# A changed order of work in two PSUM tensors, and projections converted ahead of the second exponential and the combination

## Chip, cores and metric

One NeuronCore of a Trainium2 chip runs the whole program. The metric is the device time of one execution in microseconds (us); lower is better. An engine is named as in the profile: PE (TensorE, matrix products; PEld its weight loads), DVE (VectorE), ACT (ScalarE), POOL (GpSimd), SP (the queue of SyncE, which issues DMAs).

## What is computed

A block of three layers over x of 8 batches x 1024 rows x 128 columns: an expert layer (routed, 2 of 8 experts), an attention layer, and the expert layer again. The change is in the attention layer. Cut to what matters, for each batch:

```python
xn = rms(x, w_norm_in)
probs = softmax(silu(xn.mean(1) @ router_w1) @ router_w2 + router_b2)   # three shares
p_medium, p_full = probs[:, 1], probs[:, 2]
ssm_out = ema_scan(lambdas, (1 - lambdas) * xn)                          # along the rows
q1, q2, k1, k2, v = xn @ wq1, xn @ wq2, xn @ wk1, xn @ wk2, xn @ wv
ctx = (softmax(q1 @ k1.T * sc) - slr_lam * softmax(q2 @ k2.T * sc)) @ v
mixed = ssm_out + (p_medium + p_full) * (ctx @ slr_wo)
mixed[:, -1:] += p_full * (softmax(xn[:, -1:] @ lm.T / sqrt(d)) @ lm)    # landmarks, last row
out = residual + rms(concat([mixed, xn]) @ mix_w, w_norm_out)
summary = out.mean(1, keepdims=True) @ bus_compress
published = summary @ bus_publish
out = out + 0.1 * (published @ bus_expand)
```

## The kernel before

The program is three phases: the first expert phase (until about 585 us of the span), the attention phase (`attention_phase`, about 585 to 1196 us) and the second expert phase. Nothing of the expert phases changes; the attention phase also prepares the routing of the second one for its first batches (names with `r_`, `fxn`, `flogits`).

The attention phase has one hand-written program for each engine, and semaphores (`sem`) between them; each engine works strictly in the order that is written. The loop runs over 64 tiles `n` of 128 query rows, `b = n // 8` and `t = n % 8`. In iteration n:

- PE makes the scores of tile n+2 (`pe_s`, L1342) for two maps m into `psE` (each half must have been read by the exponential of tile n+1), transposes the combined map of tile n into `psS` (`pe_pt`, L1385), on even t multiplies a pair of tiles by V into `psC` (`pe_pv`, L1403), on odd t makes the mix products of a pair into `psM` (`pe_mix`, L1426 to L1428), and for t of 0 to 5 does one step of the next batch's preparation in `psS` (`pe_step`). `psS` has two banks and serves both the transposes and the steps: `psS_free` says what the transposes wait for after a step.
- ACT copies the transposed map to SBUF (`act_pt`, L1393), makes the two exponentials of tile n+2 (`act_ex`, L1356) with, on odd t, the scaled copy of the mix between them (`act_oc`, L1439), and after them its part of the step (`act_step`).
- DVE makes the reciprocal and ratio of tile n+1 (`dve_ratio`), the two row maxima of tile n+2 (`dve_max`, L1348), the combination of the two maps of tile n+1 (`dve_pc`, L1377 and L1379), the copy of the PV product (`dve_ct`, L1410) on even t or the sum of the mix (`dve_o`, L1446) on odd t, then its part of the step (`dve_step`), and the rest: statistics, normalisation (`dve_o2`), the bus, routing.

The steps of batch b+1, one in each tile of batch b: step 0 turns xn (L1196); ACT makes from each half of the bank xnT (L1242), ema_in (L1244) and xnTh, a rounded copy (L1248), and DVE xnTl, the rest (L1286). Step 1 makes the first router layer, the landmark scores, V and sums of Y; DVE also does the scan (L1296). Steps 2 to 5 make the projections q1, k1, q2, k2: three products for each half (L1227 to L1229), which ACT rounds into `projh` (L1265, the "conversion") and DVE splits into Q or K (L1270). In steps 2 and 3 stand also the second router layer (`r2`, L1214 and L1215, with small DVE operations L1313 to L1321 and an ACT exponential L1260) and the landmark context (`r3`, L1220, added into ssmT at L1327); they use columns of bank 1, so half 1 of the projection waits for `r2_shift` and `r3_done`.

The bus of batch b-1 (mean, compress, publish, expand: products L1480, L1486, L1488, L1492, in t of 4, 5, 6, 7) uses `psM`, and so waits in between for the sums of the mixes (`o_done`). `dve_x` (L1513) adds its result to X in t of 0, and the last mix of a batch waits for that. POOL adds large arrays beside the row maxima: it waits until the scores are ready (`pool_beside`).

Of the kernel before, what the change touches and what calls it, by code (L numbers as in the profile page):

```python
# [990 lines left out]
def attention_phase(nc, persist, T, BATCH, M, RT):  # L991
# [11 lines left out]
    NT = BATCH * TT  # L1003
    PR = TT // 2
    STEPS = 6
    with ExitStack() as ctx:
# [173 lines left out]

        def psS_free(pe, b, step):

            if step == 0:
                pe.wait_ge(xTh_done, 2 * b + 2)
            elif step == 1:
                pe.wait_ge(v_done, b + 1)
                pe.wait_ge(r1_copied, b + 1)
            else:
                pe.wait_ge(proj_done, 8 * b + 2 * (step - 1))

        def pe_step(pe, b, step):
# [6 lines left out]
            elif step == 1:  # L1198
# [10 lines left out]
                i.then_inc(v_ready, 1)  # L1209
            else:  # L1210
                w = step - 2
                if step == 2:
                    pe.wait_ge(r1_done, b + 1)
                    nc.tensor.matmul(psS[:, 1, 0:3], silb[:, :], A["w2"][:, :], start=True, stop=True)  # L1214
                    nc.tensor.matmul(psS[0:NL, 1, 8:9], arow[:, :], A["ones"][0:1, 0:1], start=True,  # L1215
                                     stop=True).then_inc(r2_ready, 1)
                    pe.wait_ge(xTl_done, 2 * b + 2)
                elif step == 3:
                    pe.wait_ge(r2_done, b + 1)
                    nc.tensor.matmul(psS[:, 1, 16:17], A["lm"][:, :], acol[:, :], start=True, stop=True).then_inc(r3_ready, 1)  # L1220
# [10 lines left out]
        def act_step(act, b, step):  # L1231
            if step == 0:
                for h in (0, 1):
                    act.wait_ge(xT_ready, 2 * b + h + 1)
                    if h == 0 and b >= 1:
                        act.wait_ge(r1_ready, b)
                        act.wait_ge(ema_done, b)
                        if b >= 4:
                            act.wait_ge(flogits_ready, min(M.EARLY, b - 3))
                        if b >= 3:  # L1240
# [33 lines left out]
        def dve_step(dve, b, step):  # L1274
# [35 lines left out]
            elif step == 2:  # L1310
# [6 lines left out]
                dve_proj(dve, b, 0, 0)  # L1317
                dve.wait_ge(r2_exp, b + 1)
                link(nc.vector.reciprocal(p3[:, 5:6], p3[:, 3:4]))
                link(nc.vector.tensor_scalar(p3[:, 0:3], p3[:, 0:3], p3[:, 5:6], None, ALU.mult))  # L1320
                nc.vector.tensor_tensor(pl[:, q:q + 1], p3[:, 1:2], p3[:, 2:3], ALU.add).then_inc(r2_done, 1)  # L1321
                dve_proj(dve, b, 0, 1)
            else:
                if step == 3:
                    dve.wait_ge(r3_ready, b + 1)
                    dve.wait_ge(ema_done, b + 1)
                    nc.vector.scalar_tensor_tensor(out=ssmT[:, b % 3, SEQ - 1:SEQ], in0=psS[:, 1, 16:17], scalar=p3[:, 2:3],  # L1327
                                                   in1=ssmT[:, b % 3, SEQ - 1:SEQ], op0=ALU.mult, op1=ALU.add).then_inc(r3_done, 1)
                for h in (0, 1):
                    dve_proj(dve, b, step - 2, h)  # L1330
# [641 lines left out]
```

## Time and profile before

| | |
|---|---|
| runs shown | 1708.51 us median of 3 (1707.14 to 1711.86) |
| the profiled execution's own time | 1701.55 us |
| its span, first to last instruction | 1699.8 us |
| PE busy | 1342.6 us, 79% |
| DVE busy | 1169.1 us, 69% |
| ACT busy | 933.9 us, 55% |
| POOL busy | 754.0 us, 44% |
| mean granted PE clock | 0.888 of full speed |

Busy time is the time in which an engine executes; waiting, branching and issuing are left out. The profile also cuts the span into 40 slices, in which the attention phase is the stretch with little DMA traffic. Rows of the timeline read: start and duration in us, engine, line, operation, what is written <- what is read, shape, how many were put together, and in brackets the idle time of the engine ahead of it with what ended it. A granted clock of 1.00 is 2.4 GHz, of 0.50 is 1.2 GHz.

### The profile page before, as it was taken

The page shows a single profiled execution, that of the slowest core. Times are in us where ns is not written, and L with a number is a line of the kernel's source. Part 1 is how long each engine was busy: PE and PEld are TensorE (multiplying, and loading weights), DVE is VectorE, ACT ScalarE, POOL GpSimd, SP SyncE. Part 2 cuts the span into 40 slices and gives each one's busy share as a digit, 9 for nine tenths or more (in the row PEclk, how much of TensorE's full clock was granted, in tenths as well). Part 3 has the DMA queues.
Part 4 walks back from the last instruction along what each step waited for, and adds up shares of the span by engine and source line. Part 5 has one row for each costly group of instructions (what it writes and reads, how often), then busy time and mean ns, then how long its engine had stood idle before and what let it go on. Part 6 is the DMA issues. An engine that isn't in the chain of part 4 may idle for free. (4 is left out here: it accounts for less than half of the span.)

```text
span 1699.8 us, 22416 instructions
## 1 busy us (share of the span) xinstructions
PE 1342.6 (79%) x6296; PEld 1020.6 (60%) x6296; DVE 1169.1 (69%) x2981; ACT 933.9 (55%) x2000; POOL 754.0 (44%) x712
## 2 busy tenths in 40 slices
PE   2159999899991578888888887887489999999960
PEld 2147777677771455655666565655367777777750
DVE  7858887566662467777688888787367777566632
ACT  3226666576761457557565656554046666676740
POOL 1774777644444122222124444325106777444444
PEclk9999999999996569879787878788789999999985
DMA  9865666766742000000001000000066666766628
GB/s 303 297 214 192 214 207 218 260 219 210 249 155 68 25 25 20 6 26 1 26 1 38 13 13 14 15 12 26 6 243 202 213 220 223 255 232 216 229 71 282
DMA packets 80603, 232.05 MB, mean 137 GB/s; under 512 B 15648, under 2 KB 32864, under 8 KB 69472
## 3 DMA queue, kind: packets, MB, share of 16 engines
q1 hardware_dynamic: 62304, 193.10, 34.4%
q0 software_dynamic: 18176, 37.52, 6.1%
q8 instruction: 51, 0.84, 0.2%
q14 instruction: 72, 0.59, 0.1%
HBM read 171.51 MB, written 59.06 MB: 136 GB/s over the span
## 5 line engine op out<-in xcount | busy, mean ns | idle before, releaser
L620 POOL DMA_INDIRECT ytok<-ffn_ysb,ffn_rowid x312 | 318.5, 1021 | 343.4 <-ACT ffn_ysb L460 271.8
L565 DVE TENSOR_TENSOR ffn_hl<-ffn_h,ffn_hh 128x512 fp32r<-128x512 f32 x312 | 215.8, 692 | 165.8 <-ACT ffn_hh L446 162.5
L446 ACT ACTIVATE ffn_hh<-ffn_h 128x512 fp32r<-128x512 f32 x312 | 197.2, 632 | 230.8 <-DVE ffn_h L560 228.3
L560 DVE TENSOR_TENSOR ffn_h<-ffn_rg,ffn_psU 128x512 f32<-128x512 f32 x312 | 212.8, 682 | 67.8 <-PE ffn_psU L324 51.1
L614 POOL DMA_INDIRECT xsort<-ffn_xnd,r_sidx x192 | 198.7, 1035 | 92.4 <-issue 57.9
L439 ACT ACTIVATE ffn_rg<-ffn_psG 128x512 f32<-128x512 f32 x312 | 184.4, 591 | 62.9 <-PE ffn_psG L324 61.4
L1356 ACT ACTIVATE at_Ex<-at_psE,at_nmax 128x1024 f32<-128x1024 f32 x128 | 142.4, 1114 | 62.4 <-DVE at_nmax L1348 62.3
L1348 DVE TENSOR_REDUCE at_nmax<-at_psE 128x1 f32<-128x1024 f32 x128 | 150.3, 1216 | 4.2 <-PE at_psE L1342 4.2
L1393 ACT ACTIVATE at_PT<-at_psS 128x1024 f32<-128x1024 f32 x64 | 65.5, 1023 | 146.8 <-PE at_psS L1385 146.7
L394 PE MATMUL ffn_psY<-ffn_hh,ffn_W 128*128 128x512 f32 x312 | 129.7, 416 | 16.0 <-ACT ffn_yTs L452 15.7
L322 PE MATMUL ffn_psG<-ffn_xsh,ffn_W 128*128 128x512 f32 x312 | 139.8, 448 | 0.0
L1403 PE MATMUL at_psC<-at_PT,a_V 128*32 128x256 f32 x512 | 133.6, 420 | 0.0
L322 PE MATMUL ffn_psU<-ffn_xsh,ffn_W 128*128 128x512 f32 x312 | 125.0, 400 | 0.0
L323 PE MATMUL ffn_psG<-ffn_xsh,ffn_W 128*128 128x512 f32 x312 | 124.8, 400 | 0.0
L323 PE MATMUL ffn_psU<-ffn_xsh,ffn_W 128*128 128x512 f32 x312 | 124.8, 400 | 0.0
L324 PE MATMUL ffn_psG<-ffn_xsl,ffn_W 128*128 128x512 f32 x312 | 124.4, 399 | 0.0
L324 PE MATMUL ffn_psU<-ffn_xsl,ffn_W 128*128 128x512 f32 x312 | 124.3, 398 | 0.0
L395 PE MATMUL ffn_psY<-ffn_hh,ffn_W 128*128 128x512 f32 x312 | 123.6, 396 | 0.0
L396 PE MATMUL ffn_psY<-ffn_hl,ffn_W 128*128 128x512 f32 x312 | 123.6, 396 | 0.0
L1342 PE MATMUL at_psE<-a_K,a_Q 96*128 96x512 f32 x256 | 96.8, 507 | 26.7 <-DVE a_K L1270 16.3
L1385 PE MATMUL at_psS<-ident,at_Ex 128*128 128x128 f32 x512 | 89.3, 332 | 28.3 <-ACT at_xnTh L1248 18.1
L1385 PEld LDWEIGHTS at_psS<-ident,at_Ex 128*128 128x128 f32 x512 | 77.3, 175 | 47.7 <-ACT at_xnTh L1248 21.5
(278 smaller groups left out, 2815.1 us busy)
## 6 DMA issues: line engine op xcount, KB each, us to landing
ffn_W<-wsplit SPq DMA_DIRECT2D x78, 1024.0 KB, 5.2
ffn_W<-wsplit SPq DMA_DIRECT2D x78, 512.0 KB, 4.1
ffn_xs<-xsort SPq DMA_DIRECT2D x78, 260.0 KB, 3.8
wsplit<-ffn_W SPq DMA_DIRECT2D x8, 1536.0 KB, 7.5
at_yy<-ytok SPq DMA_DIRECT2D x16, 512.0 KB, 4.3
ffn_ysb<-ytok SPq DMA_DIRECT2D x16, 512.0 KB, 7.3
ffn_ysb<-in_weights SPq DMA_DIRECT2D x8, 768.0 KB, 8.1
ytok<-ffn_ysb,ffn_rowid POOLq DMA_INDIRECT x312, 4.1
```

What stands on the lines that cost most here:

```text
L322: nc.tensor.matmul(out, ah, bh, start=True, stop=False)
L323: nc.tensor.matmul(out, al, bh, start=False, stop=False)
L324: return nc.tensor.matmul(out, ah, bl, start=False, stop=True)
L439: nc.scalar.activation(rg[:, n % 2, :], psG[:, n % 2, 0:BLK], ACT.Relu).then_inc(relu_done, 1)
L446: nc.scalar.activation(hh[:, i % 2, f, :], h[:, n % 2, :], ACT.Copy).then_inc(hh_done, 1)
L560: nc.vector.tensor_tensor(h[:, n % 2, :], rg[:, n % 2, :], psU[:, n % 2, 0:BLK], ALU.mult).then_inc(hid_done, 1)
L565: nc.vector.tensor_tensor(hl[:, i % 2, f, :], h[:, n % 2, :], hh[:, i % 2, f, :].bitcast(F32), ALU.subtract).then_inc(hl_done, 1)
L614: pool.indirect_dma_start(xsort, bass.IndirectOffsetOnAxis(ap=sidx[:, t, r:r + 1], axis=0), xnd[:, ring(t), r, :], None).then_inc(scattere ...
L620: pool.indirect_dma_start(ytok, bass.IndirectOffsetOnAxis(ap=rowid[:, i, c:c + 1], axis=0), ysb[:, i % YR, c, :], None).then_inc(sent[i % ...
L1348: nc.vector.tensor_reduce(nmax[:, n % 3, m:m + 1], psE[:, m, :], AX.X, ALU.max, negate=True).then_inc(max_done[m], 1)
L1356: nc.scalar.activation(Ex[:, n % 3, m, :], psE[:, m, :], ACT.Exp, bias=nmax[:, n % 3, m:m + 1], accum_out=esum[:, n % 3, m:m + 1]).then_in ...
L1385: i = nc.tensor.transpose(psS[:, k // 4, tile_cols(k % 4)], Ex[:, n % 3, 1, tile_cols(k)], ident[:, :])
```

## The change

There are eight steps in place of six. Steps 2 to 5 are projections only; r2 becomes step 6 (in t of 6) and r3 step 7 (in t of 7), and the rest of the second router layer (reciprocal, scaling, share) becomes `dve_share`, ahead of the combination in t of 7. In step 0, ACT copies both halves to xnT first, which alone frees the bank; xnTh and ema_in are then made from xnT in SBUF, ema_in in one instruction of 1024 columns. For t of 2 to 5, ACT does the conversion between the two exponentials (and ahead of the scaled copy of the mix), and DVE does the splits ahead of the combination. The bus goes to t of 4, 6, 7 and to t of 0 of the batch after; its products 1 and 2 go into bank 0 of `psS`, where they don't wait for `o_done`.

```diff
         def psS_free(pe, b, step):
             if step == 0:
-                pe.wait_ge(xTh_done, 2 * b + 2)
+                pe.wait_ge(xT_done, 2 * b + 2)
...
+            elif step == 6:
+                pe.wait_ge(r2_shift, b + 1)
+            elif step == 7:
+                pe.wait_ge(r3_done, b + 1)
...
         def pe_step(pe, b, step):
...
+            elif step == 6:
+                pe.wait_ge(r1_done, b + 1)
+                nc.tensor.matmul(psS[:, 1, 0:3], silb[:, :], A["w2"][:, :], start=True, stop=True)
+                nc.tensor.matmul(psS[0:NL, 1, 8:9], arow[:, :], A["ones"][0:1, 0:1], start=True, stop=True).then_inc(r2_ready, 1)
+            elif step == 7:
+                pe.wait_ge(r2_shift, b + 1)
+                nc.tensor.matmul(psS[:, 1, 16:17], A["lm"][:, :], acol[:, :], start=True, stop=True).then_inc(r3_ready, 1)
...
                 for h in (0, 1):
-                    if h == 1 and step == 2:
-                        pe.wait_ge(r2_shift, b + 1)
-                    elif h == 1 and step == 3:
-                        pe.wait_ge(r3_done, b + 1)
                     nc.tensor.matmul(psS[:, h, :], hi, xnTh[:, half(h)], start=True, stop=False)
...
         def act_step(act, b, step):
...
-                    nc.scalar.activation(ema_in[:, half(h)], psS[:, h, :], ACT.Copy,
-                                         scale=A["woml"][:, 0:1]).then_inc(ema_scaled, 1)
-                    if h == 0 and b >= 1:
-                        act.wait_ge(proj_ready, 8 * b)
-                    nc.scalar.activation(xnTh[:, half(h)], psS[:, h, :], ACT.Copy,
-                                         scale=A["w_in"][:, 0:1]).then_inc(xTh_done, 1)
+                act.wait_ge(xT_done, 2 * b + 2)
+                if b >= 1:
+                    act.wait_ge(proj_ready, 8 * b)
+                for h in (0, 1):
+                    nc.scalar.activation(xnTh[:, half(h)], xnT[:, b % 3, half(h)], ACT.Copy).then_inc(xTh_done, 1)
...
+                nc.scalar.activation(ema_in[:, :], xnT[:, b % 3, :], ACT.Copy, scale=A["oml"][:, 0:1]).then_inc(ema_scaled, 2)
...
+        def dve_share(dve, b):
...
+            dve.wait_ge(r2_exp, b + 1)
+            link(nc.vector.reciprocal(p3[:, 5:6], p3[:, 3:4]))
+            link(nc.vector.tensor_scalar(p3[:, 0:3], p3[:, 0:3], p3[:, 5:6], None, ALU.mult))
+            nc.vector.tensor_tensor(pl[:, b % 2:b % 2 + 1], p3[:, 1:2], p3[:, 2:3], ALU.add).then_inc(r2_done, 1)
...
+        def bus_bank(k, tail):
+            return psS[:, 0, :] if k in (1, 2) and not tail else psM
...
                 if k == 1:
-                    if not tail:
-                        pe.wait_ge(o_done, PR * (b + 1) + 2)
-                    i = nc.tensor.matmul(psM[:, 0:1], A["compress"][:, :], busc[:, 0:1], start=True, stop=True)
+                    i = nc.tensor.matmul(bus_bank(k, tail)[:, 0:1], A["compress"][:, :], busc[:, 0:1], start=True, stop=True)
...
         # PE's loop
+                if b >= 1 and t == 7:
+                    pe.wait_ge(bus_done, 3 * (b - 1) + 2)
+                elif b >= 2 and t == 0:
+                    pe.wait_ge(bus_done, 3 * (b - 2) + 3)
...
-                if b >= 1 and t in (4, 5, 6, 7):
-                    pe_bus(pe, b - 1, t - 4)
+                if b >= 1 and t in (4, 6, 7):
+                    pe.wait_ge(pt_done, n + 1)
+                    pe_bus(pe, b - 1, (4, 6, 7).index(t))
+                if b >= 2 and t == 0:
+                    pe_bus(pe, b - 2, 3)
...
         # ACT's loop
                 if n + 2 < NT:
                     act_ex(act, n + 2, 0)
+                if b + 1 < BATCH and 2 <= t < 6:
+                    act_step(act, b + 1, t)
                 if t % 2 == 1 and n >= 3:
                     act_oc(act, (n - 3) // 2)
                 if n + 2 < NT:
                     act_ex(act, n + 2, 1)
                 act_routing(act, n)
-                if b + 1 < BATCH and t < STEPS:
+                if b + 1 < BATCH and not 2 <= t < 6:
                     act_step(act, b + 1, t)
...
         # DVE's loop
                     dve_max(dve, n + 2, 1)
+                if b + 1 < BATCH and 2 <= t < 6:
+                    dve_step(dve, b + 1, t)
+                if b + 1 < BATCH and t == 7:
+                    dve_share(dve, b + 1)
                 if n + 1 < NT:
                     dve_pc(dve, n + 1)
...
-                if b + 1 < BATCH and t < STEPS:
+                if b + 1 < BATCH and not 2 <= t < 6:
                     dve_step(dve, b + 1, t)
```

## Rows read from the trace of the kernel before

**Rows 1.** Windows, batches 2 and 4: length, PE PEld DVE ACT POOL busy, clock

```profile
738.76:814.41 75.65, 63.84 (x331) 46.09 (x330) 56.78 (x136) 49.67 (x116) 20.48 (x17) 0.87 0.04 15
899.36:983.94 84.58, 71.58 (x333) 51.66 (x332) 69.83 (x169) 49.45 (x112) 37.65 (x33) 0.80 0.08 26
```

**Rows 2.** Timeline of batch 2, tile 0, around the turn of xn

```profile
740.00 3.64 PE L1403 MATMUL at_psC<-at_PT,a_V 128*32 128x256 f32 x16
...
744.26 0.69 ACT L1242 ACTIVATE at_xnT<-at_psS,a_w_in 128x512 f32<-128x512 f32 x1 [0.94 <-PE at_psS L1196]
...
747.31 0.71 ACT L1248 ACTIVATE at_xnTh<-at_psS,a_w_in 128x512 fp32r<-128x512 f32 x1
748.05 0.69 DVE L1286 TENSOR_TENSOR at_xnTl<-at_xnT,at_xnTh 128x512 fp32r<-128x512 f32 x1 [1.13 <-ACT at_xnTh L1248]
...
748.07 1.09 PE L1385 MATMUL at_psS<-ident,at_Ex 128*128 128x128 f32 x8 [2.47 <-ACT at_xnTh L1248]
```

**Rows 3.** Timeline of batch 2, tile 2, until the next mark

```profile
762.02 0.22 DVE L1368 SCALAR_TENSOR_TENSOR at_ratio<-at_esum,at_nslam,at_rec 128x1 f32<-128x1 f32 x1
762.15 2.35 DVE L1348 TENSOR_REDUCE at_nmax<-at_psE 128x1 f32<-128x1024 f32 x2
763.86 5.50 PE L1403 MATMUL at_psC<-at_PT,a_V 128*32 128x256 f32 x16
...
764.48 1.28 DVE L1379 SCALAR_TENSOR_TENSOR at_Ex<-at_Ex,at_ratio 128x1024 f32<-128x1024 f32 x1
...
765.98 1.11 ACT L1356 ACTIVATE at_Ex<-at_psE,at_nmax 128x1024 f32<-128x1024 f32 x1
...
769.40 0.41 DVE L1410 COPY at_CT<-at_psC 32x256 f32<-32x256 f32 x1 [3.64 <-PE at_psC L1403]
...
769.81 0.50 PE L1227 MATMUL at_psS<-at_xnTh,a_wpH 128*128 128x512 f32 x1
...
770.36 0.23 DVE L1316 TENSOR_SCALAR at_p<-at_p 128x3 f32<-128x3 f32 x1
...
770.81 0.59 ACT L1265 ACTIVATE at_projh<-at_psS 96x512 fp32r<-96x512 f32 x1 [3.63 <-PE at_psS L1229]
...
772.63 0.74 DVE L1270 SCALAR_TENSOR_TENSOR a_Q<-at_projh,a_sgnQ,at_psS 96x512 fp32r<-96x512 f32 x1
...
773.43 1.10 PE L1385 MATMUL at_psS<-ident,at_Ex 128*128 128x128 f32 x8 [0.90 <-DVE a_Q L1270]
...
775.90 1.22 DVE L1348 TENSOR_REDUCE at_nmax<-at_psE 128x1 f32<-128x1024 f32 x1
```

**Rows 4.** Timeline of batch 2, tile 3

```profile
780.02 0.50 PE L1227 MATMUL at_psS<-at_xnTh,a_wpH 128*128 128x512 f32 x1 [1.93 <-DVE at_ssmT L1327]
...
780.95 1.44 DVE L1270 SCALAR_TENSOR_TENSOR a_K<-at_projh,a_sgnK,at_psS 96x512 fp32r<-96x512 f32 x2 [0.98 <-ACT at_projh L1265]
```

**Rows 5.** Timeline of batch 2, tiles 5 and 6

```profile
798.42 1.40 DVE L1270 SCALAR_TENSOR_TENSOR a_K<-at_projh,a_sgnK,at_psS 96x512 fp32r<-96x512 f32 x2 [1.63 <-ACT at_projh L1265]
...
799.97 1.16 PE L1342 MATMUL at_psE<-a_K,a_Q 96*128 96x512 f32 x4 [2.58 <-DVE a_K L1270]
```

**Rows 6.** Timeline, from batch 2's tile 7 into batch 3's tile 0

```profile
812.19 0.42 DVE L1446 TENSOR_TENSOR at_O<-at_O,at_psM 128x256 f32<-128x256 f32 x1 [2.08 <-ACT at_O L1439]
...
812.75 0.77 PE L1492 MATMUL at_psM<-a_expand,at_pubb 128*128 128x128 f32 x2 [1.26 <-DVE at_O L1446]
...
816.86 4.61 PE L1403 MATMUL at_psC<-at_PT,a_V 128*32 128x256 f32 x16
...
822.10 0.69 ACT L1242 ACTIVATE at_xnT<-at_psS,a_w_in 128x512 f32<-128x512 f32 x1 [1.77 <-PE at_psS L1196]
```

**Rows 7.** Batch 4's tile 1: timeline; window at half clock, columns as in rows 1

```profile
920.89 2.74 DVE L1368 SCALAR_TENSOR_TENSOR at_ratio<-at_esum,at_nslam,at_rec 128x1 f32<-128x1 f32 x1
921.24 2.36 POOL L1104 TENSOR_TENSOR X<-X,at_yy 128x1024 f32<-128x1024 f32 x1
...
907.61:924.68 17.07, 16.35 (x68) 13.56 (x67) 15.43 (x40) 5.83 (x15) 11.81 (x10) 0.50 0.06 18
```

More of the change, by code:

```diff
@@ L1004, in attention_phase @@
     PR = TT // 2
-    STEPS = 6
+    STEPS = 8
     with ExitStack() as ctx:
@@ L1255, in act_step @@
                                      accum_out=arcn[:, 1:2]).then_inc(arc_exp, 1)
-            else:
+            elif step == 6:
+                act.wait_ge(r2_shift, b + 1)
+                nc.scalar.activation(p3[:, 0:3], p3[:, 0:3], ACT.Exp, accum_out=p3[:, 3:4]).then_inc(r2_exp, 1)
+            elif step < 6:
                 for h in (0, 1):
-                    if h == 1 and step == 2:
-                        act.wait_ge(r2_shift, b + 1)
-                        nc.scalar.activation(p3[:, 0:3], p3[:, 0:3], ACT.Exp, accum_out=p3[:, 3:4]).then_inc(r2_exp, 1)
                     k = 8 * b + 2 * (step - 2) + h
@@ L1309, in dve_step @@
                 nc.vector.tensor_copy(ysum[:, b % 3:b % 3 + 1], psS[:, 0, TT * DH:TT * DH + 1]).then_inc(v_done, 1)
-            elif step == 2:
+            elif step == 6:
                 n[0] += 5
@@ L1316, in dve_step, with link @@
                 nc.vector.tensor_scalar(p3[:, 0:3], p3[:, 0:3], p3[:, 4:5], None, ALU.subtract).then_inc(r2_shift, 1)
[L1317 to L1322, printed above, removed]
-            else:
[L1324 to L1328, printed above, removed]
+            elif step == 7:
+                dve.wait_ge(r3_ready, b + 1)
+                dve.wait_ge(ema_done, b + 1)
+                dve.wait_ge(r2_done, b + 1)
+                nc.vector.scalar_tensor_tensor(out=ssmT[:, b % 3, SEQ - 1:SEQ], in0=psS[:, 1, 16:17], scalar=p3[:, 2:3],
+                                               in1=ssmT[:, b % 3, SEQ - 1:SEQ], op0=ALU.mult, op1=ALU.add).then_inc(r3_done, 1)
+            else:
                 for h in (0, 1):
                     dve_proj(dve, b, step - 2, h)
+        def dve_share(dve, b):
+            n = [9 * b + 7]
+            def link(ins):
+                n[0] = n[0] + 1
+                ins.then_inc(rchain, 1)
+                dve.wait_ge(rchain, n[0])
+            dve.wait_ge(r2_exp, b + 1)
+            link(nc.vector.reciprocal(p3[:, 5:6], p3[:, 3:4]))
+            link(nc.vector.tensor_scalar(p3[:, 0:3], p3[:, 0:3], p3[:, 5:6], None, ALU.mult))
+            nc.vector.tensor_tensor(pl[:, b % 2:b % 2 + 1], p3[:, 1:2], p3[:, 2:3], ALU.add).then_inc(r2_done, 1)
         def pe_s(pe, n):
@@ L1418, in pe_mix @@
             elif p in (1, 2) and b >= 1:
-                pe.wait_ge(bus_done, 3 * (b - 1) + (1 if p == 1 else 3))
+                pe.wait_ge(o_done, pair)
+                pe.wait_ge(bus_done, 3 * (b - 1) + 1)
             elif p == 3 and b >= 1:
@@ L1483, in pe_bus, with dve_bus @@
                 if k == 1:
[L1484 to L1486 removed]
+                    i = nc.tensor.matmul(bus_bank(k, tail)[:, 0:1], A["compress"][:, :], busc[:, 0:1], start=True, stop=True)
                 elif k == 2:
[L1488 removed]
+                    i = nc.tensor.matmul(bus_bank(k, tail)[:, 0:1], A["publish"][:, :], busc[:, 1:2], start=True, stop=True)
                 else:
                     if not tail:
[L1491 removed]
+                        pe.wait_ge(o_done, min(NT // 2, PR * (b + 1) + 3))
                     i = nc.tensor.matmul(psM[:, 0:D], pubb[:, :], A["expand"][:, :], start=True, stop=True)
             i.then_inc(bus_ready, 1)
[L1495 removed]
+        def dve_bus(dve, b, k, tail=False):
             dve.wait_ge(bus_ready, 4 * b + k + 1)
@@ L1717, in _ @@
                     pe_s(pe, n + 2)
-                if b + 1 < BATCH and 1 <= t <= STEPS:
+                if b >= 1 and t == 7:
+                    pe.wait_ge(bus_done, 3 * (b - 1) + 2)
+                elif b >= 2 and t == 0:
+                    pe.wait_ge(bus_done, 3 * (b - 2) + 3)
+                if b + 1 < BATCH and t >= 1:
                     psS_free(pe, b + 1, t - 1)
+                elif b >= 1 and t == 0:
+                    psS_free(pe, b, STEPS - 1)
                 elif n >= 1:
@@ L1790, in _ @@
                 dve_step(dve, 0, step)
+                if step == 6:
+                    dve_share(dve, 0)
             dve_max(dve, 0, 0)
@@ L1818, in _ @@
                         dve_o2(dve, b - 1)
-                    if t in (4, 5, 6):
-                        dve_bus(dve, b - 1, t - 4)
+                    if t in (4, 6, 7):
+                        dve_bus(dve, b - 1, (4, 6, 7).index(t))
                 if b >= 2 and t == 0:
```

24 lines of the change are left out of this document (8 added, 16 removed).

## The prediction

> **What bounds the kernel now.** I read the 40 slices first: the change lies in the attention phase (about 585 to 1196 us of the span); the two expert phases around it are not touched. Then the windows by batch: while batch 2 runs and batch 3 is prepared, 75.65 us pass, of which DVE is busy 56.78, PE 63.84 and ACT 49.67; in batch 4, which also carries routing, 84.58, with DVE 69.83 and PE 71.58 [rows 1]. No engine is full: eight tiles run in a loop in which DVE, ACT and PE hand work to each other in program order. Third I read the timeline tile by tile. The mark I use is the start of the first row maximum of a tile (DVE L1348), as nearly all that ACT does next waits for it; from mark to mark is one tile. Batch 2's tiles 0 to 7 take 13.7, 9.7, 13.7, 8.9, 7.3, 8.7, 5.8 and 7.9 us (the starts of L1348, two of them in [rows 3]); the reader is to see there that DVE's work of a tile, some 6 us with the projections, is stretched by waits for PE and ACT, and that these waits are not the same in each tile.
>
> **The change, tile by tile.** All is counted from mark to mark for one batch; seven batches (0 to 6) prepare a successor.
>
> Tile 0 (turning xn). Before, bank psS is free when ACT has made six copies out of it: ACT starts at 744.26 and ends the last xnTh at 748.02, and PE's transposes stand 2.47 us for it [rows 2]. Now two xnT copies free it: two times 0.77 us, so at 745.8, and PE gains 2.2 us. But PE isn't late there: the next row maximum waits for DVE's X (L1513) and statistics, which stand behind xnTl, which waited 1.13 us for the second xnTh [rows 2]. The order is now xnT, xnT, xnTh, xnTh, ema. xnTh is read from SBUF, a case with no row; I bound it by 0.59 (L1265, [rows 3]) and 0.71 (L1248, [rows 2]) and take 0.63, with 0.57 from start to start. The second ends at 747.05 in place of 748.02, so xnTl, X and the mark come 0.9 us sooner (bounds 0.7 to 1.1). The one ema of 1024 columns (1.11, as an exponential of that size [rows 3], to 1.38, twice the 0.69 of a half [rows 2]) now holds up only the next PT copy, which ends about when it did. The ScalarE order gives nothing more.
>
> The Trainium skill (VectorE: DVE Perf Modes, section on the TRN2 errata) puts a ScalarE read from SBUF at 52 cycles above one from PSUM; that speaks against this edit, and as an estimate worked out from that page would cost 0.13 us a batch, so the sum would be 0.9 us less good.
>
> Tile 1: mark to mark unchanged; step 1 on PE and the scan on DVE follow X and move with it. 0.
>
> Tile 2. Taken away: two router products and DVE's seven small operations, with PE's wait for them. But the order on DVE and ACT turns. Before: PV product on PE until 769.36 (5.50 us), and meanwhile DVE combines (L1379, at 764.48) and ACT does its second exponential at 765.98; DVE then idles 3.64 us until the CT copy, and ACT idles 3.63 us [rows 3]. The cover is thus there already. After: DVE and ACT wait for the products with the combination and the exponential undone. From the same start: PE's products begin at 769.4, conversion of half 0 at 770.4, of half 1 at 771.3 to 771.9, split of half 1 until 772.7, then combination (0.15 + 1.28) until 774.1, CT copy 774.5, and the rest as before (2.5 us from the end of the last split to the next mark: 773.37 to 775.90, [rows 3]): next mark 777.0. A loss of 1.1 to 1.2, and the transposes start at 774.1, not 773.43: what they are late for now is the combination. If PE's PV were short, the loss would go down to about nothing; if it stays at half clock it is this. Take +1.2.
>
> Tile 3: PE's wait for r3 (1.93) goes, and DVE's wait for the first conversion (0.98) shrinks to 0.75, as the conversion now follows the first exponential (max 1.2, exponential 1.2, conversion 0.6, against two maxima of 2.35) [rows 4]. The ssmT correction leaves too, one small operation. Against that the combination stands behind both splits, and the transposes wait for it; DVE's work is the same in another order. From mark to mark that is 0.2 to 0.4 less at best, and PE, which comes later to its transposes, can take that back: 0.
>
> Tile 4: PE comes out of PV 3.64 us [rows 2] after its transposes, so half 0 is converted about 1 us after the maxima: +0.2. Tile 5: DVE idled 1.63 us before the splits, and the next tile's scores waited 2.58 for K [rows 5]; now the wait is about 1.2 (mix and products end at the same time) and the combination fills what came before; the bus step (0.15) leaves: 7.8 against 8.7. -0.9.
>
> Tile 6 gets the router: DVE's four small operations (end of the CT copy 769.81 to 770.59 in [rows 3], so 0.8) come where a bus step of 0.3 and a wait for PV of 0.9 stood: 0. ACT's small exponential waits for them, and behind it stand the xn scalings (1.3 us), which end about when the next PT copy may start: nothing, but 1 us if DVE is late. Tile 7: the share (three small operations of about 0.2 each, as L1316 [rows 3]) stands ahead of the combination, but DVE waited 2.08 us there for O; r3 and a bus step add 0.5; gone is PE's wait of 1.26 for O ahead of the last bus product, with the 0.77 of it [rows 6]. -0.3.
>
> Sum of an ordinary batch: -0.9 + 1.2 + 0.2 - 0.9 - 0.3 = -0.7; seven of them -4.9. Two terms are particular. In batch 3's tile 0 the scores came late behind that bus product, so that the transposes came late and PV took 4.61 us, much of it at half clock, and ACT then idled 1.77 [rows 6]. With scores and transposes some 2.5 us sooner and PV at 3.64 [rows 2] the turn of xn ends 3.5 us sooner, ACT and DVE with it, and the ema is off the path: -3.9 beyond the rest. Batches 4 and 5 run more at half clock, so the waits taken away in tiles 3 and 6 are longer: -1 each (bounds 0 and -2.3). Total -4.9 - 3.9 - 2 = -11 us. The extra steps ahead of batch 0's first tile (about 2 us of small operations, before inside steps 2 and 3) and the bus product after the loop (under 1 us) I put at 0, with -2 to +2. The profiled execution took 1701.55, so 1690.6 for one like it; the runs shown have a median of 1708.51, 7 above, and I set the forecast against that: **1697.5 us**.
>
> Outside the sum: DVE operations with two SBUF inputs are held while a POOL addition runs (ratio L1368: 2.74 us, beside 2.36 on POOL [rows 7]; its plain length is 0.22 [rows 3]). POOL starts when scores are ready, and the change shifts these against DVE. In batches 4 and 5 two to four such meetings fall into each batch; one more or less in each of seven batches is +-2.1 x 7, +-15 us at worst, likely a third of it.
>
> **The rivals.**
> *Slower: the combination enters the bank's loop.* In tiles 2 to 5 the transposes now wait for products, conversion, split and combination, where before they waited for the first three. Price 1.4 us a tile, 28 tiles. It decides where that loop is longer than DVE's own work, that is from about 9 us on: transposes 1.1, PV 3.64, products 1.7, conversion 0.6, split 0.75, combination 1.4 is 9.2 at full clock, and over 11 with PV at 5.5 [rows 3]. If it binds in half of the tiles, 14 x 1.4 = +20, less the 0.9 x 7 and 3.9 of tile 0: +10, **1718**. For it: the 3.64 us idle of DVE in tile 2 is this loop. Against: DVE has 8.8 us of work in tile 3 and over 10 in tiles 4 of batches 4 and 5.
> *No change.* The bank is freed sooner, but PE's idle time was never what ended last, and tile 2's loss takes tile 0's gain; batch 3's gain doesn't come: -4.9 + 4 or so, **1708**.
> *Faster by the clock.* TensorE falls to half of its clock in tile 1, behind tile 0's idle stretches: 907.61 to 924.68 is wholly at 0.50, 1.2 of its 2.4 GHz [rows 7]. In ordinary batches tile 0's stretches of 2.47 and about 0.8 shrink to one of 1.8. If the clock holds through tiles 1 and 2, PV there takes 3.6, not 5.5, and the whole of tile 1 in batches 4 and 5 becomes DVE's (9.7, as in batch 2, not 12.4): about -2 to -2.5 in six batches, -14 beyond the sum, **1683**. Against it: in batches 4 and 5 PE gets ahead and idles as long in sum. The Trainium skill (TensorE: Matmul & The Clock Gate, Part 1) says that the reduced clock is the default and that activity releases it, which by itself favours this rival; the trace agrees that the fall follows idle time.
>
> **How the numbers follow.** The sum as worked out 0.50 (its own range 1688 to 1706, from the bounds of tile 0, the heavy batches and a third of the meetings), no change 0.17, the slower rival 0.18, the clock 0.15. What a measurement of this kernel can tell from no change is 0.3%, 5 us. Faster: 0.45 of the first and 0.15 of the clock, 0.60; within: 0.05, 0.15 of no change and 0.02 of the slower rival, 0.22; slower 0.18. The range 1678 to 1716 takes in the clock's case and the lower half of the slower one.
>
> **What would show it.** Right, if the profile after has xnTl's second wait under 0.6 us, no wait of the transposes for xnTh, tile 2 longer from mark to mark by about 1 us with the combination as releaser of the transposes, tile 5 shorter by about 1, and no PE wait for O at the bus products. Wrong, if the transposes wait for the combination in most of tiles 2 to 5 and these tiles grow; if DVE meets POOL more often; or if the granted clock of the batches' windows moves by over 0.03 from 0.80 to 0.87.

## The result and the profile after

| | before | after |
|---|---|---|
| time, median, us | 1707.83 (1702.45 to 1711.86, 4 runs) | 1689.09 (1687.56 to 1690.54, 4 runs) |
| profiled execution / its span | 1701.55 / 1699.8 | 1687.56 / 1685.8 |
| mean granted clock of the span | 0.888 | 0.895 |
| batches 0 to 6, first mark to last | 547.5 | 535.9 |

The ratio is 0.9895, 95% interval 0.987 to 0.992: 18.7 us less by the medians, 14.0 in the profiled executions. The forecast was 1697.5, from a sum of -11 us.

From mark to mark (the start of the first row maximum, L1348 before, L1359 after), summed over batches 0 to 6:

| tile | 0 | 1 | 2 | 3 | 4 | 5 | 6 | 7 |
|---|---|---|---|---|---|---|---|---|
| before | 87.8 | 73.7 | 84.7 | 63.1 | 68.2 | 65.9 | 47.9 | 56.0 |
| after | 82.6 | 63.4 | 93.0 | 58.1 | 70.5 | 57.5 | 47.5 | 63.4 |
| difference | -5.2 | **-10.4** | +8.3 | -5.1 | +2.3 | -8.5 | -0.4 | **+7.4** |
| forecast | -10.2 | 0 | +8.4 | 0 | +1.4 | -6.3 | 0 | -2.1 |

The differences add up to -11.6; 2.2 more go ahead of the first mark. The forecast's last 2 us were given to batches 4 and 5 without a tile. So the sum came out near the forecast partly by luck: tiles 1 and 3 took 10.4 and 5.1 us less than was forecast, tiles 0 and 7 5.0 and 9.5 more, and these misses nearly cancel.

The windows of batches 2 and 4 and one that begins with batch 4's tile 1 (columns as in [rows 1]; the number behind POOL's is the clock):

```profile
735.35:816.83 81.48, 73.00 (x338) 52.02 (x337) 61.29 (x136) 49.14 (x110) 19.41 (x17) 0.79 0.04 14
896.28:972.15 75.87, 67.03 (x333) 47.89 (x332) 62.71 (x169) 49.03 (x111) 38.87 (x33) 0.86 0.09 29
907.20:917.44 10.24, 10.24 (x46) 9.72 (x44) 10.00 (x22) 4.04 (x13) 8.63 (x8) 0.50 0.06 20
```

Batch 2 became 5.8 us longer at a lower clock (0.87 to 0.79), batch 4 8.7 us shorter at a higher one (0.80 to 0.86). Of the seven batches only batch 2 lost clock; the six others gained 0.01 to 0.06.

Batch 2's tile 0, timeline, for [rows 2]:

```profile
742.74 0.69 ACT L1240 ACTIVATE at_xnT<-at_psS,a_w_in 128x512 f32<-128x512 f32 x1 [2.36 <-PE at_psS L1201]
...
744.21 1.15 ACT L1246 ACTIVATE at_xnTh<-at_xnT 128x512 fp32r<-128x512 f32 x2
...
744.24 1.09 PE L1396 MATMUL at_psS<-ident,at_Ex 128*128 128x128 f32 x8
744.88 1.29 DVE L1288 TENSOR_TENSOR at_xnTl<-at_xnT,at_xnTh 128x512 fp32r<-128x512 f32 x2 [2.32 <-ACT at_xnTh L1246]
...
747.45 0.46 PE L1438 MATMUL at_psM<-a_mixA,at_ssmT 128*128 128x128 f32 x2 [2.12 <-DVE X L1527]
```

The two xnT copies free the bank: the transposes start at 744.24, and neither they nor xnTl wait for a second xnTh. What PE waits for now is X, 2.12 us ahead of the mix (before 0.85). Batch 2's tile 2, for [rows 3]:

```profile
761.28 4.89 PE L1414 MATMUL at_psC<-at_PT,a_V 128*32 128x256 f32 x16
...
767.10 1.28 ACT L1267 ACTIVATE at_projh<-at_psS 96x512 fp32r<-96x512 f32 x2 [3.59 <-PE at_psS L1230]
...
767.73 1.43 DVE L1272 SCALAR_TENSOR_TENSOR a_Q<-at_projh,a_sgnQ,at_psS 96x512 fp32r<-96x512 f32 x2 [5.81 <-ACT at_projh L1267]
768.28 1.10 ACT L1367 ACTIVATE at_Ex<-at_psE,at_nmax 128x1024 f32<-128x1024 f32 x1
...
769.14 1.27 DVE L1390 SCALAR_TENSOR_TENSOR at_Ex<-at_Ex,at_ratio 128x1024 f32<-128x1024 f32 x1
...
770.56 1.86 PE L1396 MATMUL at_psS<-ident,at_Ex 128*128 128x128 f32 x8 [0.31 <-DVE at_Ex L1390]
...
773.27 2.35 DVE L1359 TENSOR_REDUCE at_nmax<-at_psE 128x1 f32<-128x1024 f32 x2
```

DVE and ACT now stand through the PV product with the combination and the second exponential undone (DVE 5.81 us, where it stood 3.64 for the CT copy), and the transposes wait for the combination, as forecast. The longest waits of PE from 595 to 1130 us, and further down that for the combination (engine, line, waited for; us in total, times, longest); first two of the kernel before, then those of after:

```profile
PE at_psS L1385 <- ACT at_xnTh L1248: 18.1, 7, 3.1
...
PE at_psM L1486 <- DVE at_O L1446: 14.2, 4, 4.7
```

```profile
PE at_psE L1353 <- ACT at_Ex L1367: 30.2, 28, 1.8
PE at_psE L1353 <- DVE a_K L1272: 18.7, 7, 4.9
PE at_psM L1438 <- DVE X L1527: 10.6, 5, 2.1
...
PE at_psS L1396 <- DVE at_Ex L1390: 2.5, 8, 0.3
```

PE's waits for xnTh (18.1 us in 7) and, at the bus, for the tensor O, the sum of the mix (14.2 us, and 6.4 at L1492), are gone. Those for X (3.3 before), K (14.8 before) and the delayed exponential (2.8 before) are longer; the last is a wait that the prediction did not name. To keep the tensor O apart from a part of the change that is called O below, it is written `at_O` from here on.

**Tile 1**, the largest miss. Batch 4, timeline of after, for [rows 7]:

```profile
904.61 0.46 PE L1438 MATMUL at_psM<-a_mixA,at_ssmT 128*128 128x128 f32 x2 [2.12 <-DVE X L1527]
...
907.04 2.35 DVE L1359 TENSOR_REDUCE at_nmax<-at_psE 128x1 f32<-128x1024 f32 x2
...
914.07 2.05 PE L1353 MATMUL at_psE<-a_K,a_Q 96*128 96x512 f32 x4
...
914.80 0.41 DVE L1310 COPY a_V<-at_psS 128x256 f32<-128x256 f32 x1
...
915.38 0.22 DVE L1379 SCALAR_TENSOR_TENSOR at_ratio<-at_esum,at_nslam,at_rec 128x1 f32<-128x1 f32 x1
...
917.12 2.36 POOL L1104 TENSOR_TENSOR X<-X,at_yy 128x1024 f32<-128x1024 f32 x1
```

The same place before, with what [rows 7] doesn't show:

```profile
908.74 0.77 PE L1426 MATMUL at_psM<-a_mixA,at_ssmT 128*128 128x128 f32 x2 [0.72 <-DVE X L1513]
...
911.17 2.35 DVE L1348 TENSOR_REDUCE at_nmax<-at_psE 128x1 f32<-128x1024 f32 x2
...
920.12 2.05 PE L1342 MATMUL at_psE<-a_K,a_Q 96*128 96x512 f32 x4
...
920.30 0.42 DVE L1308 COPY a_V<-at_psS 128x256 f32<-128x256 f32 x1 [1.29 <-PE at_psS L1208]
```

Count from the mark, 911.17 before and 907.04 after. Before, PE fell to half clock at 907.61, 3.6 us ahead of the mark, and the mix ran slowly (0.77 for the first product pair, not 0.46), so that the V products behind it started later; DVE stood 1.29 us for the last of them, and the ratio came at 9.7 us. After, the fall comes at 907.20, behind the mix. The V products run at half clock here too, but they start earlier; the V copy waits for nothing, and the ratio comes at 8.3. POOL's addition (L1104) is recorded 10.08 us behind the mark in both. Before, the ratio was held for 2.74 us, now it takes 0.22. So 1.4 us are the late ratio, by PE's clock, and 2.5 the meeting with POOL, together the 3.9 by which this tile went from 12.39 to 8.47.

**Tile 7** grew in four batches: +1.3 in batch 1, +1.5 in batch 2, +4.2 in batch 5 and +1.0 in batch 6. In the first two, DVE meets POOL:

```profile
732.63 2.38 POOL L1099 TENSOR_TENSOR at_yy<-at_yy 128x1024 f32<-128x1024 f32 x1 [6.53 <-PE at_psE L1353]
733.18 1.93 DVE L1516 TENSOR_SCALAR at_pubb<-a_ones,at_psS 128x128 f32<-128x128 f32 x1
...
814.52 2.37 POOL L1099 TENSOR_TENSOR at_yy<-at_yy 128x1024 f32<-128x1024 f32 x1 [9.50 <-PE at_psE L1353]
814.55 2.36 DVE L1379 SCALAR_TENSOR_TENSOR at_ratio<-at_esum,at_nslam,at_rec 128x1 f32<-128x1 f32 x1
```

In batch 5 PE is wholly at 0.50 from 1040.32 to 1053.98. The routing's products take 3.56 us and the first pair of the mix 0.78 (before, at full clock in this tile, 1.82 and 0.47), so the mix ends late, and DVE waits 3.90 us for `at_O`:

```profile
1042.49 3.56 PE L1603 MATMUL at_psC<-c_wr,at_ema_in 128*128 128x8 f32 x16
...
1045.91 0.78 PE L1438 MATMUL at_psM<-a_mixA,at_ssmT 128*128 128x128 f32 x2
...
1049.74 0.62 ACT L1451 ACTIVATE at_O<-at_psM,at_coef 128x128 f32<-128x128 f32 x2 [5.05 <-PE at_psM L1440]
...
1050.40 0.42 DVE L1458 TENSOR_TENSOR at_O<-at_O,at_psM 128x256 f32<-128x256 f32 x1 [3.90 <-ACT at_O L1451]
```

### The profile page after: what moved, and what is told of

Read it like the earlier page. It is cut to its first block and busy times, and to the rows that moved or that the text cites. A ratio compares the mean times of both kernels' runs of the same rounds, so it can differ in the third digit from the quotient of the medians.

```text
span 1685.8 us, 22446 instructions
## 1 busy us (share of the span) xinstructions
PE 1346.6 (80%) x6296; PEld 1015.7 (60%) x6296; DVE 1162.3 (69%) x2981; ACT 934.4 (55%) x1992; POOL 759.7 (45%) x712
## 5 line engine op out<-in xcount | busy, mean ns | idle before, releaser
L1367 ACT ACTIVATE at_Ex<-at_psE,at_nmax 128x1024 f32<-128x1024 f32 x128 | 142.1, 1111 | 73.7 <-DVE at_nmax L1359 73.7
L1359 DVE TENSOR_REDUCE at_nmax<-at_psE 128x1 f32<-128x1024 f32 x128 | 150.3, 1215 | 0.7 <-PE at_psE L1353 0.7
L394 PE MATMUL ffn_psY<-ffn_hh,ffn_W 128*128 128x512 f32 x312 | 129.5, 415 | 16.0 <-ACT ffn_yTs L452 15.7
L1414 PEld LDWEIGHTS at_psC<-at_PT,a_V 128*32 128x32 f32 x512 | 59.7, 122 | 68.0 <-issue 28.7
L1353 PEld LDWEIGHTS at_psE<-a_K,a_Q 96*128 96x128 f32 x256 | 48.8, 222 | 84.5 <-ACT at_Ex L1367 58.4
```

What stands on the lines that cost most here:

```text
L394: nc.tensor.matmul(psY[:, 0, 0:BLK], w[:, 0, :], h_h, start=f == 0, stop=False)
L1359: nc.vector.tensor_reduce(nmax[:, n % 3, m:m + 1], psE[:, m, :], AX.X, ALU.max, negate=True).then_inc(max_done[m], 1)
L1414: i = nc.tensor.matmul(psC[0:DH, 0:2 * P], A["V"][:, q, k, :], PT[:, pair % 2, k, :], start=k == 0, stop=k == TT - 1)
```

## The experiments

The change has four parts, which can be put in or taken out alone: **T**, the new step 0; **O**, the early order in steps 2 to 5; **B**, the bus's second and third product in psS, the fourth in the next tile 0; **S**, the routing's small products and the share in steps 6 and 7 and tile 7. My theory was that each part has a price of its own, that of the prediction's steps. The rival: the parts need each other, as an early order delays `at_O`, on which the old bus waits, and puts the routing's chain ahead of the combination. A third view came from the traces: TensorE's clock makes the time, so that filling a wait would give the gain by itself.

| parts | median, us | ratio to before, 95% |
|---|---|---|
| T | 1686.81 | 0.9876 (0.9848 to 0.9905) |
| O | 1736.18 | 1.0168 (1.0138 to 1.0197) |
| T O | 1712.94 | 1.0036 (1.0020 to 1.0051) |
| T S | 1698.28 | 0.9951 (0.9935 to 0.9968) |
| T S B | 1703.66 | 0.9972 (0.9956 to 0.9989) |
| T S O | 1711.27 | 1.0021 (1.0004 to 1.0038) |
| T B O | 1708.65 | 1.0018 (1.0001 to 1.0034) |
| S B O | 1721.56 | 1.0077 (1.0048 to 1.0106) |
| T S B O, the change | 1689.09 | 0.9895 (0.9870 to 0.9920) |
| T, O in steps 3 and 5 only | 1680.87 | 0.9845 (0.9825 to 0.9865) |
| T S B, O in steps 3 and 5 only | 1686.80 | 0.9875 (0.9847 to 0.9903) |

**Order undone (T S B).**

```diff
-                if b + 1 < BATCH and 2 <= t < 6:
-                    act_step(act, b + 1, t)
...
-                if b + 1 < BATCH and not 2 <= t < 6:
+                if b + 1 < BATCH and t < STEPS:
                     act_step(act, b + 1, t)
```

(and the same for `dve_step`.)

> The changed kernel with the order of steps 2 to 5 put back: ACT converts after the second exponential, DVE splits after the combination; all else as changed. Theory A (the turn of the order is a loss that the other parts outweigh): tiles 2 lose their 8.3 us over seven batches and a little more, tiles 4 their 2.3, tiles 5 give back about 5 of 8.5; 1682 to 1687 us, 2 to 7 below the changed kernel's 1689. Rival R (early conversion frees the bank and is where the gain comes from, as the change says): 1698 to 1705 us.

Measured 1703.66, 14.6 more than the change, in the rival's range: with the other parts in, the order is a gain. Tile 2 gives back 7.8, as my step said, but tile 4 loses 6.0, tile 5 8.3 and tile 6 3.3. Two waits of PE grow: that of the scores for K (after: 18.7), and that of the transposes for K, which after has not at all:

```profile
PE at_psE L1353 <- DVE a_K L1272: 29.9, 7, 6.2
...
PE at_psS L1396 <- DVE a_K L1272: 10.1, 7, 1.7
```

**New step 0 undone (S B O).**

```diff
-                act.wait_ge(xT_done, 2 * b + 2)
...
-                    nc.scalar.activation(xnTh[:, half(h)], xnT[:, b % 3, half(h)], ACT.Copy).then_inc(xTh_done, 1)
+                    nc.scalar.activation(xnTh[:, half(h)], psS[:, h, :], ACT.Copy,
+                                         scale=A["w_in"][:, 0:1]).then_inc(xTh_done, 1)
```

> The changed kernel with step 0 put back: six copies out of the bank in the old order, and the transposes wait for the last xnTh. Theory A (the turn of xn gives tile 0 its 5.3 us and, by the earlier X and mix, tile 1 its 10.4): 1699 to 1704 us. Rival B (tile 1's gain comes with the moved bus, which no longer holds PE in tile 7, or with chance in where the clock falls): only tile 0's part returns, 1693 to 1696 us.

Measured 1721.56, 32.5 more than the change and above both ranges (its profiled execution is a short one, 1711.03). Tiles 0 and 1 lose 6.8 and 8.6, about as theory A had it, and tile 4 loses 8.0, where nothing was edited.

**Bus undone (T S O).**

```diff
-                if b >= 1 and t in (4, 6, 7):
-                    pe.wait_ge(pt_done, n + 1)
-                    pe_bus(pe, b - 1, (4, 6, 7).index(t))
+                if b >= 1 and t in (4, 5, 6, 7):
+                    pe_bus(pe, b - 1, t - 4)
```

(with all products in psM, and their waits for `at_O`.)

> The changed kernel with the bus put back: four products in t of 4 to 7 in psM, with their waits for O; all else as changed. Theory A: tiles 7 (7.4 us worse with the change) get back up to 4, PE's waits for O return but PE isn't what ends last: 1686 to 1692 us. Rival B (the moved bus carries the gain of tiles 0, 1 and 5): 1697 to 1703 us.

Measured 1711.27, 22.2 more than the change and above both ranges. In the profiled execution, a long one of 1723.23, tiles 4 to 6 lose 12.2, 13.8 and 6.6, and tile 7 gains 6.9. PE waits for `at_O` ahead of the bus's second and fourth product; the first of these waits is longer than before (14.2), the second is not (6.4):

```profile
PE at_psM L1497 <- DVE at_O L1457: 20.4, 5, 6.0
...
PE at_psM L1503 <- DVE at_O L1457: 5.3, 5, 1.5
```

**Order in steps 3 and 5 only (T S B).** `2 <= t < 6` becomes `t in (3, 5)` in all four places.

> The changed kernel with the early conversion and split in steps 3 and 5 alone; steps 2 and 4, where the PV product stands between the transposes and the projections on PE, in the old order. Theory A: tiles 2 and 4 get back 8 to 10 us, tiles 3 and 5 keep theirs: 1678 to 1681 us. Rival R: each early step is worth the same, so half of its gain goes: 1694 to 1698 us.

Measured 1686.80, between the two ranges. Tile 2 gains 8.7 and tile 4 1.8, tile 5 loses 3.6 and tile 7 2.4. It can't be told from the change; the even tiles' early order is not where the gain is.

**Order alone (O).** The diff of the change for `act_step` and `dve_step`, on the kernel before.

> The kernel before with one part of the change alone: in steps 2 to 5 the conversions of ScalarE and the combinations of VectorE stand ahead of the second exponential and of the weighted combination, everything else as before (the bus on psM in t = 4 to 7, the old step 0). Theory S (the parts stand each for itself, and the order is worth the 14.6 us that its undoing cost in the changed kernel): about 1692 us (1689 to 1696). Theory D (the early order puts O, on which three products of the old bus wait in psM, behind two combinations): tiles 4 to 7 longer by 3 to 8 us in the sum over seven batches each, 1708 to 1722 us, with longer waits of TensorE for O than the 14.2 and 6.4 us of before.

Measured 1736.18, slower than both theories said: tile 2 +14.1 and tile 4 +15.7 against before. PE's waits for `at_O`:

```profile
PE at_psM L1486 <- DVE at_O L1446: 21.1, 5, 5.5
...
PE at_psM L1492 <- DVE at_O L1446: 6.4, 5, 1.4
```

The first is longer than before (14.2), the second as before (6.4): that is far less than 29 us. Most of the loss lies in the even tiles 2 and 4. There PV stands ahead of the products, and the early order makes DVE and ACT wait for both; how much of the loss this makes no run separates.

**New step 0 alone (T).** The hunk of step 0 and its two waits, on the kernel before.

> The kernel before with the new step 0 alone (xnTh converted from xnT in SBUF behind both copies, one wide copy for the scan's input, the products wait for the copies only). Theory S (the part stands for itself): the xnTh wait in tile 1 (18.1 us in seven batches) goes, and with it 10 to 17 us: 1690 to 1697 us. Theory D (what is freed at tile 0 only shifts to the wait for X in tile 1, since the bus's last product still comes late in tile 7): tile 0 down by 3 to 5 us in the sum, tile 1 up or the same, 1702 to 1708 us.

Measured 1686.81, below both ranges: **this part alone gives what the whole change gives**. Tile 1 falls by 11.8, tile 0 by 3.5, tiles 4 and 6 by 2.7 and 4.5, and tile 2 grows by 5.2 without any edit in it. The wait for X grows to 10.6 in 5, as theory D had it, and yet the time falls: what counted in tile 1 of batches 4 and 5 (8.52 and 8.50 here) was when the V products end.

**PE's waits filled, in after and in before.** Products are added that nothing reads; the second kernel has five of them ahead of tile 1's transposes and two at the wait for X.

```diff
             elif p == 3 and b >= 1:
+                for _ in range(4):
+                    nc.tensor.matmul(psC[:, 0:256], ident[:, :], xnT[:, b % 3, 0:256], start=True, stop=True)
                 pe.wait_ge(xf_done, b)
```

> The changed kernel with four products of 128x256 more, about 0.45 us each at full clock by those of line 1414, into the idle psC while TensorE waits for X in tile 1 (2.1 us there, five batches); nothing reads them. Theory C (the wait is what drops TensorE's clock in tiles 1 and 2, and the clock makes the time): the half-clock stretch at the start of tile 1 (10 to 14 us in five batches) goes or shrinks by half, PV in tile 2 falls from 4.9 to near 3.7 us, and 1.5 to 3 us a batch go: 1674 to 1682 us. Theory D (the parts depend on each other by order and data, and the clock only shows it): 1687 to 1691 us, clock as in the changed kernel.

> The kernel before with the same kind of filling: five products of 128x256 ahead of the transposes of tile 1, where TensorE waits 2.5 us for xnTh, and two more while it waits 0.85 us for X, in batches 2 to 6; nothing reads them. Theory C: the half-clock stretch over tiles 1 and 2 (13.7, 10.2, 17.1, 17.1 and 13.7 us) shrinks by half, PV in tile 2 goes from 5.5 to near 4 us, and 1.5 to 3 us a batch go: 1692 to 1700 us, which would be most of the change's gain without any of its edits. Theory D: 1705 to 1710 us.

In after: 1709.84, ratio to before 1.0014 (0.9992 to 1.0037), 20.7 more than the change. Windows of batch 4's tiles 1 and 3, first with the filling, then of after:

```profile
908.72:917.21 8.49, 6.16 (x39) 5.13 (x38) 8.24 (x21) 4.04 (x13) 7.15 (x7) 0.71 0.05 17
931.53:942.59 11.06, 9.63 (x29) 6.81 (x28) 7.75 (x18) 5.27 (x14) 9.91 (x11) 0.50 0.02 7
```

```profile
907.04:915.52 8.48, 8.48 (x39) 8.07 (x39) 8.24 (x22) 4.04 (x13) 7.14 (x7) 0.51 0.05 17
928.54:936.89 8.35, 6.17 (x24) 3.71 (x23) 7.69 (x19) 5.69 (x14) 7.69 (x9) 0.86 0.00 1
```

The filling did raise the clock in tile 1 (0.51 to 0.71), and the tile took 8.49 instead of 8.48: its V copy waits for nothing in either, and the clock is not what ends it. Then the half clock came in tile 3, which has no filling, over all of it (0.86 to 0.50), and cost 2.7 us. Summed over the batches, tiles 3 and 4 lose 7.3 and 10.1 of the 18.3 us, and the time at half clock grows from 174 to 209 us. Theory C is wrong here, and D's range, which expected no loss, is passed too.

In before: 1703.93, ratio 0.9982 (0.9966 to 0.9998). Batch 4's tile 1:

```profile
903.47 2.33 PE L1723 MATMUL at_psC<-at_xnT,ident 128*128 128x256 f32 x10
...
908.53 0.49 PE L1428 MATMUL at_psM<-a_mixA,at_ssmT 128*128 128x128 f32 x2
...
911.06 2.35 DVE L1348 TENSOR_REDUCE at_nmax<-at_psE 128x1 f32<-128x1024 f32 x2
...
918.83 0.40 DVE L1308 COPY a_V<-at_psS 128x256 f32<-128x256 f32 x1
...
919.40 0.22 DVE L1368 SCALAR_TENSOR_TENSOR at_ratio<-at_esum,at_nslam,at_rec 128x1 f32<-128x1 f32 x1
```

The mix now runs at full clock (0.49), the ratio comes 8.34 us behind the mark and is not held, and the tile takes 8.48 instead of 12.39, as in after (8.48), without any part of the change. Batch 5's tile 1 takes 8.50. That shows the cause of tile 1 in these two batches. But tile 2 of batch 4 goes from 10.98 to 13.64; over seven batches tile 1 gains 9.3, tile 2 loses 5.8, and the whole is only 3.1 us faster, above the 1692 to 1700 of theory C. So the view that the clock by itself makes the time falls: in these two runs a stretch that gained clock was followed by one that lost some or all of the time again.

**New step 0 and order (T O); order and bus undone (T S); new step 0 and odd order.** The same hunks, combined.

> The kernel before with two parts of the change: the new step 0 and the early order in steps 2 to 5; the bus and the small products of the routing stay where they were. Theory B (the order is dear as long as the bus's products wait in psM for an O that it makes late; what moves of the small products is worth nothing): like the changed kernel with only the bus put back, which took 1711.3 us, so 1708 to 1715, with over 20 us of TensorE's wait for O in front of the bus. Theory R (the dear part of that run was the small products in steps 6 and 7, and the order itself gains some 14 us behind the new step 0): 1670 to 1678 us.

> The changed kernel with the order of steps 2 to 5 and the bus both put back: what is left of the change is the new step 0 and the small products of the routing in steps 6 and 7. The new step 0 alone took 1686.8 us, with the small products and the moved bus, in the old order, 1703.7 us. Theory B (the 17 us between them are the moved bus, whose products and waits come behind those of the late order): 1684 to 1690 us. Theory R (they are the small products and the share, which in steps 6 and 7 stand in the way of tile 7): 1700 to 1706 us.

> The new step 0 alone, with the early order in steps 3 and 5 only. Theory B (O of the odd tiles is made late by the early order there, and two of the bus's products wait for it): 1692 to 1702 us, TensorE's waits for O above the 13.1 and 8.7 us that they take with the new step 0 alone. Theory R (the odd tiles gain by the early order as they did in the changed kernel, where tiles 3 and 5 took 57.4 and 61.1 us against 62.4 and 65.4 with the new step 0 alone): 1676 to 1683 us.

T O took 1712.94, as theory B said: like T S O (1711.27), so with the old bus and the early order the small products neither help nor hurt. T S took 1698.28: of the 17 us between T and T S B 11.5 are the small products and 5.4 the bus behind them, so neither theory holds alone (T B was not run). T with the odd order took **1680.87**, the best of all, and better than the change (0.9845, up to 0.9865, against 0.9895, from 0.9870), though the interval overlaps that of T alone (from 0.9848). Theory B's delay of `at_O` is there (PE's wait for it 24.8 us in six) and costs nothing in sum. Theory R has the number but not the reason: tiles 3 and 5, at 61.0 and 67.9, don't gain in sum over T alone (62.4 and 65.4), while tile 4 falls to 57.0 (65.6 with T alone).

**Small products put back (T B O).** `STEPS` is 6 again, and the second router layer, its exponential, the share and the landmark stand in steps 2 and 3.

> The changed kernel with the small products of the routing, their exponential and the share put back into steps 2 and 3; the new step 0, the early order and the moved bus stay. In the late order, behind the new step 0, moving the small products cost 11.5 us (1686.8 to 1698.3); with the early order and the old bus it made no difference (1712.9 against 1711.3). Theory I (it depends on the order: with the early order the chain of the share stands ahead of the weighted combination in tile 2, so that putting it back gives nothing or costs some us): 1687 to 1697 us, tile 2 not below the 93.0 us of the changed kernel. Theory J (the 11.5 us are a price of steps 6 and 7 whatever the order, mostly in tiles 4, 6 and 7): 1675 to 1681 us, tile 7 back near 56 us.

Measured 1708.65, 19.6 more than the change, more than theory I said; theory J is out. Tile 2 loses 6.7 and tile 4 16.6, tile 7 gains 5.0. DVE waits for the router's products in front of the combination, in each of seven tiles (us in total, times, longest):

```profile
DVE at_acol L1314 <- PE at_psS L1215: 32.1, 7, 5.2
```

These products stand behind PV on PE; the early order puts the DVE chain that needs them ahead of the combination. The wait is new only in part: that for the first conversion falls at the same time, from 54.2 to 31.8.

What follows from the whole: the order is worth +29.2 us alone, +26.1 behind T, +13.0 behind T and S, and -14.6 behind T, S and B. Bus and small products cost 5.4 and 11.5 in the late order and are worth 22.2 and 19.6 in the early one. Behind T, no combination of the whole order, S and B that was run gains, and the incomplete ones lose 11.5 to 26.1; the full set on top of T gives +2.3 us, which is within the measurement. So the parts don't add up, as the rival theory said. Its two reasons are shown only in part. The wait for `at_O` grows by 7 us where the loss is 29 (O alone), and with T and the odd order, the fastest kernel of all, it is longer still. Against T alone, tile 4 loses 9.8 to 21.5 us in each incomplete set, and half-clock time there goes up (4.4 us in seven batches after, 18.0 with T S B, 30.3 with T S O); what of that is cause and what is effect stays open.

## Why the prediction was right and where not

**Right.** The sign, the size of the sum (-11; -14.0 in the profiled executions), the latter with luck, as misses of over 15 us on either side cancelled in it, and the signs listed at its end: no wait for xnTh, the combination as releaser of the transposes, tile 5 shorter (-1.2 a batch; with O alone it is not), no wait for `at_O` at the bus's products. Tile 2 was put at +1.2 a batch and measured +1.2, and the order's own share of it is 7.8 us in seven batches (order undone); but batch 2, from which the step was worked out, stayed as it was (13.75 and 13.69, with PV at 4.89 and not 5.50), and batches 4 and 5 lost 2.0 and 2.9. Tile 4 was +0.2, measured +0.3; tile 6, 0 and -0.1. In tile 0, batches 4 and 5 gained 1.05 each (0.9 forecast), and batch 3 3.6 (4.8 forecast).

**Wrong: "Tile 1: step 1 on PE and the scan on DVE follow X and move with it. 0."** Measured -10.4, 7.6 of it in batches 4 and 5; another 2.2 are in batch 0, and no run was read for them. The step saw the scan but not the V copy behind it, which follows PE's V products and their clock, and it took the held ratio of [rows 7] for one meeting out of many. Whether it comes depends on when the ratio does. In all fourteen traces batch 4's and 5's ratio in tile 1 runs in 0.22 us if it comes up to 9.32 us behind the mark (19 times) and takes 2.74 to 3.10 if it comes at 9.40 or later (9 times).

**Wrong: "Tile 7: -0.3."** Measured +1.06 a batch. What was counted went as said (PE's wait of 1.26 for `at_O` is gone). The moved bus and the small products together brought the rest: tile 7 takes 55.8 with T, 56.8 with T S, 64.0 with T S B, and 58.4 with T B O. The meetings were left outside the sum, and half-clock time in that tile went from 13.0 to 38.2 us.

**Mis-sized.** Tile 3: 0, measured -0.7 a batch. The wait of 1.93 that goes with the small products was set against PE's later transposes; T S shows 58.5 where T has 62.4. Tile 0: -0.9 a batch held in batches 4 and 5 but not in 1 and 2 (+1.6 and +0.8, with 2 and 5 us of the tile at half clock where before had none). "Batches 4 and 5: -1 each": they took 8.7 and 0.9 less in all. The tiles named, 3 and 6, gave 1.8 and 0.8 of that; the largest part is tile 1, 3.9 and 3.7 less, which batch 5 loses again in tiles 2 and 7.

**The rivals.** "The combination enters the bank's loop" was priced at 1.4 us a tile and doesn't bind in the change (the transposes wait 2.5 us for it in 8 tiles); its sign came in every kernel that has the whole order without the rest of the set, but not by the wait it named: there, too, the transposes wait only 2.5 to 5.0 us for it. "Faster by the clock" named the place of the largest gain: it put tile 1 of batches 4 and 5 at 9.7, from 12.4, and they took 8.5 and 8.8. But the clock didn't hold through tiles 1 and 2, as it said: it held until the mix was done, PV in batch 2's tile 2 took 4.89 and not 3.6, and batch 2's clock fell. Two of the text's three signs of being wrong came: the batches' clock moved by over 0.03, in both directions, and meetings became more frequent. In batches 0 to 6, 16 operations of DVE took over 0.5 us more than the median of their line beside a POOL operation before, and 19 after, though the excess went from 29.2 to 26.8 us. The no-change rival falls.

**What the parts do** was read wrongly: the text priced the order at +0.5 us a batch (tiles 2, 4 and 5) as if it stood alone, and the new step 0 at 0.9 a batch and 3.9 once. The runs give T -20.2 us by itself.

The shortfall in the time, 8.4 us, is 3.0 of the sum and, for the rest, that the sum was set against a median 7 us above the profiled execution before, where after's median lies 1.5 above its own.

## What to carry to other kernels

Before a tile is priced at nothing, look at what ends it on each engine, and how far that end is from the next operation of a neighbour that can hold it: here 0.4 us decided over 2.5. Price a reordering together with the edits that make room for it, and then without each of them; four parts that looked like four terms were one term and a set of three that cancelled out. And try the smallest part first: the new step 0, with at most the odd order, is simpler and as fast or faster.

## What was not expected of the hardware

ScalarE's rounded copy from SBUF (L1246) took 0.62 us in the mean of 16, against 0.70 for the one out of PSUM before (L1248), so the edit made it faster. That is no gain of SBUF over PSUM, as the old copy also carried a scale: the conversion out of PSUM without one (L1267, as many columns, 96 partitions in place of 128) took 0.59. The Trainium skill (VectorE: DVE Perf Modes, section on the TRN2 errata) has a ScalarE read from SBUF 52 cycles dearer; the copies without a scale agree in sign, 0.62 against 0.59.

A DVE operation's record can start ahead of the POOL addition that holds it, and ends with it: in [rows 7] the ratio starts 0.35 us ahead (920.89 and 921.24) and both end at 923.6. In batch 5's tile 1 of T with the odd order it starts 0.7 us ahead. Not only operations with two SBUF inputs are held: `pubb`, with one input in SBUF and one in PSUM, took 1.93 us instead of 0.28.

Products that nothing reads raised the granted clock of their own stretch, and a later stretch fell to 1.2 GHz (batch 4's tile 3, 0.86 to 0.50). The Trainium skill (TensorE: Matmul & The Clock Gate, Part 1) says that activity releases the full clock; the filled stretch agrees (0.51 to 0.71), and the time, 20.7 us more, shows that this bought nothing.
